# Source selects of GpSimd moved ahead of two norms, and edge loops written out, in a four-layer graph network

## The diff under test

SEL_FIRST goes from 28 to 12. Selects 0 to 11 of GpSimd move from behind the scatter one-hots to ahead of root(3), with a wait for v_mm (the product that reads wv is done) and the wait for the first half of the source row. Selects 12 to 31 now all stand ahead of root(4); the last four were taken between the ac_lo instructions of the first four chunks. VectorE's and ScalarE's loops over chunks 4 to 31, which were hardware loops of 7 turns with 4 chunks each and addresses from a register, are written out with constant addresses.

```diff
--- before.py
+++ after.py
@@ -31,7 +31,7 @@
 T_V, T_SOFT, T_ATTN, T_PROJ, T_NORM2, T_MLP, T_NORM3, T_LIFT = 4, 8, 9, 11, 19, 21, 26, 28
 POOL_OH = 10
 OH_DVE = 16
-SEL_FIRST = 28
+SEL_FIRST = 12
 Y0_POOL = 5
 WARM = 12
 UNROLL = 4
@@ -262,7 +262,7 @@
                     P[4 + c % 4][:, :].rearrange("p (q u) -> p q u", q=4))
 
         def y_of(c, m):
-            return cols[:, bass.ds(C_Y + 4 * c + m, 1)]
+            return cols[:, C_Y + 4 * c + m:C_Y + 4 * c + m + 1]
 
         block = ctx.enter_context(nc.Block())
 
@@ -336,6 +336,17 @@
             pool.tensor_tensor(un[:, :], hn[:, :], brow[:, 0, :], ALU.add).then_inc(hb_ready, 1)
 
             pool.tensor_tensor(xs[:, :], xs[:, :], brow[:, 1, :], ALU.add).then_inc(hb_ready, 1)
+
+            def select(c):
+
+                g, i = divmod(c, EC // 2)
+                pool.tensor_scalar(gsel[g][:, i, :], src_i[g][:, i * 128:(i + 1) * 128], iota_p[:, :], None,
+                                   ALU.is_equal).then_inc(gsel_ready, 1)
+
+            pool.wait_ge(v_mm, 1)
+            pool.wait_ge(in_srow[0], 16)
+            for c in range(SEL_FIRST):
+                select(c)
             root(3)
 
             pool.wait_ge(xr_ready, 1)
@@ -346,19 +357,10 @@
             for c in range(OH_DVE, EC):
                 pool.tensor_scalar(oh[:, c, :], iota_row[:, :], end_f[:, 1, c:c + 1], None,
                                    ALU.is_equal).then_inc(oh_ready, 1)
-
-
-            def select(c):
-
-                g, i = divmod(c, EC // 2)
-                pool.tensor_scalar(gsel[g][:, i, :], src_i[g][:, i * 128:(i + 1) * 128], iota_p[:, :], None,
-                                   ALU.is_equal).then_inc(gsel_ready, 1)
-
-            pool.wait_ge(in_srow[0], 16)
-            for c in range(EC // 2):
+            for c in range(SEL_FIRST, EC // 2):
                 select(c)
             pool.wait_ge(in_srow[1], 16)
-            for c in range(EC // 2, SEL_FIRST):
+            for c in range(EC // 2, EC):
                 select(c)
             root(4)
 
@@ -372,9 +374,6 @@
                 pool.wait_ge(ac_rounded, c + 1)
                 pool.tensor_tensor(ac_lo[b][:, :], prod[b][:, 1:5, :].rearrange("p q u -> p (q u)"), ac_hi[b][:, :],
                                    ALU.subtract).then_inc(ac_left, 1)
-
-                if SEL_FIRST + c < EC:
-                    select(SEL_FIRST + c)
             root(5)
 
             pool.wait_ge(rst_ready, 2)
@@ -473,7 +472,7 @@
 
                 if not first:
                     act.wait_ge(scattered, c - UNROLL + 1)
-                one = oh[:, bass.ds(c, 1), :].rearrange("p a n -> p (a n)").bitcast(f32)
+                one = oh[:, c, :].bitcast(f32)
                 for m in range(3):
                     last = act.activation(ysel[k][:, m, :], one, ACT.Copy, scale=y_of(c, m + 1))
                 last.then_inc(ysel_ready, 1)
@@ -496,11 +495,10 @@
                 first_product(k, k)
                 weigh(k, k, True)
             rounded(UNROLL - 2, UNROLL - 2)
-            with act.Fori(1, EC // UNROLL) as i:
-                for k in range(UNROLL):
-                    first_product(i * UNROLL + k, k)
-                    weigh(i * UNROLL + k, k, False)
-                    rounded(i * UNROLL + (k - 1), (k - 1) % UNROLL)
+            for c in range(UNROLL, EC):
+                first_product(c, c % UNROLL)
+                weigh(c, c % UNROLL, False)
+                rounded(c - 1, (c - 1) % UNROLL)
             rounded(EC - 1, UNROLL - 1)
             act.wait_ge(bd_done, 1)
             act.activation(msgT[:, 4:7, :], P[7][:, 0:384], ACT.Copy).then_inc(msgT_act, 1)
@@ -746,7 +744,7 @@
             def messages(c, k, first):
 
                 g, p, t = P[k], prod[k], tdot[k]
-                w = tpw[:, bass.ds(c, 1), :].rearrange("p a (q u) -> p (a q) u", q=4)
+                w = tpw[:, c, :].rearrange("p (q u) -> p q u", q=4)
                 dve.wait_ge(t0_ready, c + 1)
                 if not first:
                     dve.wait_ge(scattered, c - UNROLL + 1)
@@ -773,9 +771,8 @@
             dve.wait_ge(tpw_dve, len(by_dve))
             dve.wait_ge(y0_in, EC - len(y0_by_pool) - len(y0_on_the_way))
             dve.wait_ge(y0_pool, len(y0_by_pool))
-            with dve.Fori(1, EC // UNROLL) as i:
-                for k in range(UNROLL):
-                    messages(i * UNROLL + k, k, False)
+            for c in range(UNROLL, EC):
+                messages(c, c % UNROLL, False)
             dve.wait_ge(scattered, EC)
             for g in range(2):
                 dve.tensor_copy(msg[:, 2 * g:2 * g + 2, :],
```

## The computation

```python
h = relu(layernorm(x)); x = x + L0(h, edge_index, ...)      # attention, then MLP behind an inner norm
h = relu(layernorm(x)); x = x + L1(h, edge_attr_4, edge_attr_8, ...)
h = relu(layernorm(x)); x = x + L2(h, src, dst, ...)
h = relu(layernorm(x)); x = x + L3(h, edge_index, ...)

# L1:
x0, x1 = _lin_irreps(x0, x1, W_up0, W_up1)                 # the "lift"
...
tpw = h @ W_mlp4 / sqrt(HIDDEN)                            # h from edge_attr_8, not from x
w1, w2, w3, w4 = split(tpw, 4)
s0, s1 = x0[sender], x1[sender]
y0, y1 = edge_attrs[:, 0:1], edge_attrs[:, 1:4]
p1 = w1 * s0 * y0
p2 = (w2 * s0)[:, :, None] * y1[:, None, :]
p3 = w3[:, :, None] * s1 * y0[:, None, :]
p4 = w4 * einsum('eum,em->eu', s1, y1) / SQRT3
msg = segment_sum(concatenate(...), receiver, num_nodes)
```

## Baseline

| | |
|---|---|
| median of 3 runs | 184.41 us (184.01 to 185.4) |
| profiled execution: time, span | 184.4 us, 182.6 us |
| granted clock, mean | 0.969 |
| busy: PE / DVE / ACT / POOL | 169.1 / 144.8 / 119.7 / 102.6 us |
| PE busy from 60 to 84 us | 24.00 of 24 us |
| PE busy from 104 to 144 us (edge stage) | 40.00 of 40 us |
| DVE idle ahead of the edge loop (at 99.86 us) | 0.52 us |
| DMA of the core from 33 to 53 us | about 425 GB/s |
| DMA from 53 to 54, from 54 to 55 us | 90, 16 GB/s |

### One profiled run, no edit

How to read it: one execution, slowest core, us unless ns; L and a number is a source line. 1 busy time by engine, 2 the same in 40 slices (tenths; PEclk the granted TensorE clock), 3 DMA queues, 4 the chain that set the end, 5 groups by cost and what they waited for, 6 DMA issues and landing times. The chain is left out here.

```text
span 182.6 us, 3376 instructions
## 1 busy us (share of the span) xinstructions
PE 169.1 (93%) x937; PEld 128.4 (70%) x939; DVE 144.8 (79%) x408; ACT 119.7 (66%) x308; POOL 102.6 (56%) x116
## 2 busy tenths in 40 slices
PE   7989994999989999998699899999999998799994
PEld 2344993757569999996466577777777776589962
DVE  0699998984486988871898999999999966797451
ACT  2445970476279877739398799999999940177200
POOL 2279200000089999999959667767768670380010
PEclk9969999699999999999789999999999999999998
DMA  5999203999960600000000000399100000000001
GB/s 130 430 408 407 70 4 93 429 425 425 420 280 2 230 4 0 2 0 4 0 0 2 0 0 0 57 384 424 57 0 4 0 2 0 0 4 0 0 0 57
DMA packets 4011, 21.70 MB, mean 119 GB/s; under 512 B 717, under 2 KB 1485, under 8 KB 2062
## 3 DMA queue, kind: packets, MB, share of 16 engines
q1 hardware_dynamic: 3822, 21.26, 29.6%
q10 hardware_dynamic: 176, 0.27, 0.5%
HBM read 21.27 MB, written 0.26 MB: 118 GB/s over the span
## 5 line engine op out<-in xcount | busy, mean ns | idle before, releaser
L373 POOL TENSOR_TENSOR ac_lo<-prod,ac_hi 128x512 fp32r<-128x512 f32 x32 | 41.2, 1289 | 15.2 <-ACT ac_hi L484 15.2
L323 POOL TENSOR_TENSOR rstd<-ve,neghalf 128x1 f32<-128x1 f32 x6 | 3.8, 637 | 53.7 <-DVE ve L549 53.7
L478 ACT ACTIVATE ysel<-oh,cols 128x128 f32 (+1 forms) x96 | 31.3, 392 | 0.0
L406 ACT ACTIVATE tpw<-bank 128x512 f32<-128x512 f32 x29 | 15.4, 611 | 17.4 <-PE bank L872 17.4
L1023 PE MATMUL bank<-ysel,prod 128*128 128x384 f32 x64 | 26.0, 487 | 0.1
L354 POOL TENSOR_SCALAR gsel<-src_i,iota_p 128x128 fp32r<-128x128 int32 x32 | 22.5, 719 | 0.0
L484 ACT ACTIVATE ac_hi<-prod 128x512 fp32r<-128x512 f32 x32 | 20.1, 628 | 3.6 <-DVE prod L760 2.9
L1025 PEld LDWEIGHTS bank<-oh,prod 128*128 128x128 f32 x64 | 12.1, 189 | 8.5
L760 DVE TENSOR_TENSOR prod<-bank,tpw 128x384 f32<-128x384 f32 x32 | 17.3, 541 | 0.0
L984 PE MATMUL bank<-hT,w 128*128 128x128 f32 x128 | 16.6, 275 | 0.2 <-issue 0.2
L763 DVE TENSOR_TENSOR prod<-tdot,tpw 128x128 f32<-128x128 f32 x32 | 16.6, 520 | 0.0
(11 more groups left out here) (173 smaller groups left out, 418.8 us busy)
## 6 DMA issues: line engine op xcount, KB each, us to landing
w<-in_w SPq DMA_DIRECT2D x8, 1024.0 KB, 12.0
l2w<-in_l2w SPq DMA_DIRECT2D x2, 2048.0 KB, 9.8
wqk<-in_wqk SPq DMA_DIRECT2D x1, 2048.0 KB, 8.8
src_i<-in_srow SPq DMA_DIRECT2D x2, 1024.0 KB, 13.2
wv<-in_wv SPq DMA_DIRECT2D x1, 1024.0 KB, 10.8
wout<-in_wout SPq DMA_DIRECT2D x1, 1024.0 KB, 14.3
brow<-in_brow SPq DMA_DIRECT2D x1, 768.0 KB, 12.2
xs<-in_x SPq DMA_DIRECT2D x1, 256.0 KB, 4.1
```

The lines of the kernel that those rows point to most:

```text
L373: pool.tensor_tensor(ac_lo[b][:, :], prod[b][:, 1:5, :].rearrange("p q u -> p (q u)"), ac_hi[b][:, :], ALU.subtract).then_inc(ac_left, 1)
L406: act.activation(tpw[:, c, :], P[4 + c % 4][:, :], ACT.Copy, scale=PATH_SCALE).then_inc(tpw_act, 1)
L478: last = act.activation(ysel[k][:, m, :], one, ACT.Copy, scale=y_of(c, m + 1))
```

## Measured

The edit cost 5.4% of the run time.

The changed kernel takes 194.0 us (193.75 to 194.27), against 184.24 us for the kernel before it: a ratio of 1.054 with a 95% interval of 1.0488 to 1.0591. The profiled execution has a span of 192.1 us, 9.5 us more than before, and a mean granted clock of 0.938 instead of 0.969.

The account below looks back on a forecast made before the run. The prediction took the serial chain through the third norm's root, held back by the source row's landing, to decide the time. Sum: 184.4 + 12 + 1.5 - 2.8 - 0.7 = 194.4 us; range 191.0 to 197.5.

Parts of the forecast that it names:

- the third root starts about 12 us later: GpSimd, third norm: twelve selects wait for the source row, landing at about 55.2 us, and hold the root back; +12 us.
- nothing absorbs it: TensorE behind the third norm: busy without a break soon after, so the root's delay of 12 us passes on in full.
- The term for the clock: TensorE after 12 idle us: its clock will be low, as at 0.67 after a shorter idle; +1.5 us.
- The gain at the fourth root: Fourth norm, GpSimd: its root no longer holds anything, so xup_hi can start when the lift ends; -2.8 us.
- The term for the edge stage: Edge stage: VectorE's entry gap and four selects go, while written-out loops change little as TensorE has no idle time; -0.7 us.

## Review

### Why the prediction was right

The forecast was 194.4 us, in a range of 191.0 to 197.5; measured were 194.0 us.

**The cause.** Twelve source selects were put ahead of GpSimd's third inverse root, and they read a source row that is queued behind 8 MB of weights. The row lands 21.6 us after its issue, at about 55.1 us, 4 to 5 us after the root used to start. The third root (the inverse root of the variance in the norm ahead of layer 0's MLP) went from 50.70 to 62.18 us, and VectorE's norm, TensorE's transposes and the whole MLP behind them went with it. With the row loaded ahead of the weights (the early row), and all else of the change in place, the kernel took 180.64 us: 13.4 us less, and less than the 184.51 us of the kernel before in the same series (ratio 0.982, 95% interval 0.9751 to 0.9892). With no weights ahead of them, the 1 MB halves of the row landed in 4.3 to 4.8 us.

**The step "the third root starts about 12 us later"** was right: 11.48 us. It was read from one number of the trace before, the landing of a load that nobody had waited for yet. The selects took 6.97 us for twelve, less than the 7.5 to 8.5 that was reckoned; VectorE was idle meanwhile, as the lower figure assumed. A select took 0.58 us there, 0.71 on average where VectorE worked beside GpSimd in the kernel before, and 0.79 for the twenty behind the root in the changed one. How long VectorE is busy does not explain this by itself: with the row loaded ahead of the weights, twelve selects took 0.61 us each while VectorE was busy for two thirds of the time, as it was beside those that took 0.71. What makes a select longer was not tested.

The Trainium skill's page "DMA: Bandwidth & Descriptors", in its section "Queues, rings and completion order", says that each DMA engine consumes the descriptors of its ring in order. The traces agree: the same row took 21.6 us from issue to landing behind the weights and 4.3 to 4.8 us ahead of them.

**The step "nothing absorbs it"** was right: TensorE stood still for 12.0 us, and the stretches behind show nothing that made up for it. With the clock kept up, the third root to the fourth variance takes 31.46 us against 31.35 before, and the part behind the edge stage lasted 31.48 us against 31.50. What became shorter in between, the fourth root's wait and the edge stage, also became so in the kernel with the early row, where nothing had been lost before.

**The term for the clock, 1.5 us,** had the right mechanism and was a little small: 2.1 us. The granted clock was 0.50 from 64 to 68 us and 0.75 from 68 to 72, and with 48 unused products that kept TensorE at work in the gap it was 1.00 and the stretch from the third root to the fourth variance fell from 33.54 to 31.46 us. The Trainium skill's page "TensorE: Matmul & The Clock Gate", Part 1, calls the halved clock the default state that activity releases; the two kernels, which differ only in TensorE's work during the same wait, agree with it (0.50 against 1.00 from 64 to 68 us).

**The gain at the fourth root, 2.8 us,** was right: xup_hi, the scaled result of layer 1's first product (the lift), starts 2.80 us sooner behind the third root in the kernel with the early row, which had no low clock there. A caution belongs with it. In the changed kernel GpSimd waited 3.08 us for the fourth variance, most of it because the low clock had delayed VectorE and TensorE. With the early row it waits 0.55 us, and with the unused products 0.56. The forecast had the fourth root done 30.2 us behind the third; with the early row it is done after 32.3 us, as the twenty selects took 15.08 us instead of 14.2 and the root then waited for its variance. That is still ahead of the lift's end at 34.5, but little more work would fit ahead of the fourth root.

**The term for the edge stage, 0.7 us,** was too small, and its account incomplete: from xup_hi to the first copy of msg the stage became 1.37 us shorter. Of this 0.45 us lie ahead of the first message instruction (3.33 us from xup_hi, then 2.88). Before, those first gathers ran at a mean granted clock of 0.67 (88 to 92 us) and took 0.43 us from start to start; now they take 0.23. The forecast had shown that row but priced only the clock that the change would lose, not the one it might keep. This part is not owed to the change alone: with only the loops written out, the fourth root still held xup_hi back, yet the granted clock was 1.00 there and from xup_hi to the first message instruction it took 2.85 us. The loops' entry gives about 0.5 us (59.74 to 59.22 us with the loops alone), and 0.4 us remain for the four selects that no longer stand between ac_lo instructions (59.22 to 58.82). The traces show that share where the selects stood: from the first message instruction to the start of the fifth ac_lo it takes 10.24 us with the selects there (loops written out) and 9.82 without them (the kernel with the early row).

Summed from the two traces: 11.48 + 2.2 - 2.8 - 1.37 = 9.5 us, which is the difference of the spans (the 2.2 us are the stretch with the low clock). The forecast's sum was 10.0. That it came so close is in part luck: the delay of the root was put 0.5 us too high and the clock 0.6 too low, and the edge stage's gain 0.7 too low, and the first two nearly cancel. The mechanism that decides the outcome, the root held back by the row's landing, does not rest on that luck.

### What to carry to other kernels

Before work is moved into an engine's idle time, look up when its inputs land, not when they were issued: a load that nobody waited for has a landing time in the trace, and its place in the DMA queue can make it an input of the critical path. An engine's program is serial, so a wait that is put ahead of a small instruction of the critical chain (here one 128x1 root of 0.57 us) delays all that hangs on it; the same move with the 1 MB load put ahead of the weights took 180.64 us, less than the kernel before. Price such a delay with the clock that TensorE loses in it, and look where else the clock is low before.

### What the runs showed of the hardware

- The clock after a short idle time is not the same from run to run. In the kernel before TensorE was held up by the fourth root, and the granted clock from 88 to 92 us was 0.67. The kernel with only the loops written out has the same wait (VectorE's nscale waits 3.25 us for the root, against 3.26), and its granted clock was 1.00 from 86 to 94 us.
- This does not explain why the kernel before varied by 3.5 us in 17 runs. That execution with the clock at 1.00 there was one of the longest of its kernel (185.18 us): it had lost 1.8 us ahead of the third root, and its granted clock was 0.50 from 32 to 36 us and 0.76 from 36 to 40, against 0.65 and 1.00 in the kernel before. Nor does the mean clock tell a long run: at 0.972 the kernel before took from 183.73 to 186.09 us. The changed kernel and the one with the row loaded ahead of the weights (the early row) varied by about 0.5 us in four runs each, but the one with unused products in TensorE's wait by 2.3. The cause of the spread stays open.
- GpSimd's select of 128x128 from int32 took 0.58 us on average with VectorE idle, 0.61 with VectorE busy for 4.90 of 7.32 us (the kernel with the early row), 0.71 with 13.65 of 19.85 us, and 0.79 with 12.71 of 15.79 us. So its time goes with more than VectorE's busy share; with what, was not tested.
